# Forming the global attention's combined weight inside the local stage's first turns

## The diff under test

The ten small loads of the global weights are issued between the first and the second image. The block that centres the weights moves into the end of VectorE's second turn of the local pipeline, the block that forms the parts into the end of its third. TensorE forms the product in its second turn, in bank 7. GpSimd's reduction over partitions is gone: TensorE turns the column of 128 partial maxima into a row, VectorE reduces that row to one number, and a product with a column of ones spreads it to 128 partitions.

```diff
@@ sync
             load_x(0)
-            load_x(1)
             for d, s in ((wq2, Wq), (wk2, Wk), (wv2, Wv)):
...
             sp.dma_start(ber[:, :], beta.to_broadcast([128, C])).then_inc(S["glob_weights_loaded"], 16)
+            load_x(1)
@@ gpsimd
-            g.wait_ge(S["product_max_ready"], 1)
-            g.partition_all_reduce(sc[:, 1:2], sc[:, 0:1], 128, bass.bass_isa.ReduceOp.max).then_inc(S["product_max_ready"], 1)
@@ tensor, out_turn(u)
                 if u >= 1:
                     t.wait_ge(S["residual_ready"], u)
+                else:
+                    t.wait_ge(S["product_part_ready"], 1)
@@ tensor, at the end of each turn of the local pipeline
+                if it == 1:
+                    t.wait_ge(S["glob_weights_centred"], 3)
+                    t.matmul(bank[7][:, 0:128], wq2[:, :], wk2[:, :], start=True, stop=True).then_inc(S["glob_products_ready"], 1)
+                    t.transpose(bank[7][:, 128:192], wv2[:, :], cs[0:64, C_ID:C_ID + 64]).then_inc(S["glob_products_ready"], 1)
+                elif it == 2:
+                    t.wait_ge(S["product_max_ready"], 1)
+                    t.matmul(bank[7][0:1, 256:384], sc[:, 0:1], ident, start=True, stop=True).then_inc(S["glob_products_ready"], 1)
+                    t.wait_ge(S["product_max_ready"], 2)
+                    t.matmul(bank[7][:, 448:449], ones[0:1, :], sc[0:1, 3:4], start=True, stop=True).then_inc(S["glob_products_ready"], 1)
@@ tensor, behind the pipeline
-            t.wait_ge(S["glob_weights_centred"], 3)
-            t.wait_ge(S["tokens_t_copied"], UNITS)
-            t.matmul(bank[2][:, 0:128], wq2[:, :], wk2[:, :], start=True, stop=True).then_inc(S["glob_products_ready"], 1)
-            t.transpose(bank[3][:, 0:64], wv2[:, :], cs[0:64, C_ID:C_ID + 64]).then_inc(S["glob_products_ready"], 1)
@@ vector, centre_weights(): the old code, moved; prepare_weights(): the old code but for
+                v.tensor_reduce(sc[:, 0:1], an[:, :], AX.X, ALU.max, apply_absolute_value=True).then_inc(S["product_max_ready"], 1)
+                v.wait_ge(S["glob_products_ready"], 3)
+                ch(v.tensor_reduce(sc[0:1, 3:4], bank[7][0:1, 256:384], AX.X, ALU.max))
+                v.tensor_scalar(sc[0:1, 3:4], sc[0:1, 3:4], 1e-30, None, ALU.max).then_inc(S["product_max_ready"], 1)
+                v.wait_ge(S["glob_products_ready"], 4)
+                ch(v.tensor_copy(sc[:, 1:2], bank[7][:, 448:449]))
@@ vector, at the end of each turn of the local pipeline
+                if it == 1:
+                    centre_weights()
+                elif it == 2:
+                    prepare_weights()
```

More of the change, by code:

```diff
@@ L1020, in split, with centre_weights, prepare_weights @@
                 return v.tensor_tensor(dst[:, :, C:C + n], src[:, :, 0:n], dst[:, :, 0:n], ALU.subtract)
+            def centre_weights():
+                v.wait_ge(S["glob_weights_loaded"], NW2)
+                for wgt in (wq2, wk2, wv2):
+                    for hf in (1, 0):
+                        l = v.tensor_scalar(wgt[:, 64 * hf:64 * hf + 64], wgt[:, 64 * hf:64 * hf + 64], wgt[:, 63:64], None, ALU.subtract)
+                        if hf:
+                            ch(l)
+                    l.then_inc(S["glob_weights_centred"], 1)
+            def prepare_weights():
+                v.wait_ge(S["glob_products_ready"], 2)
+                ch(v.tensor_copy(wvx[:, 0:64], bank[7][:, 128:192]))
+                ch(v.tensor_tensor(wvx[:, 64:66], cs[:, C_ID + 63:C_ID + 65], cs[:, C_ID + 127:C_ID + 129], ALU.add))
+                ch(v.tensor_copy(an[:, :], bank[7][:, 0:128]))
+                v.tensor_reduce(sc[:, 0:1], an[:, :], AX.X, ALU.max, apply_absolute_value=True).then_inc(S["product_max_ready"], 1)
[4 more added lines that the diff above has]
+                ch(v.tensor_copy(sc[:, 1:2], bank[7][:, 448:449]))
+                ch(v.reciprocal(sc[:, 2:3], sc[:, 1:2]))
+                ch(v.tensor_scalar(an[:, :], an[:, :], sc[:, 2:3], None, ALU.mult))
+                for j in range(3):
+                    v.tensor_copy(a3[:, j, :], an[:, :]).then_inc(S["product_part_ready"], 1)
+                    if j < 2:
+                        v.wait_ge(S["product_part_ready"], j + 1)
+                        ch(v.tensor_tensor(an[:, :], an[:, :], a3[:, j, :], ALU.subtract))
             ch(v.memset(o, 0.0))
```

## What the kernel has to compute

```python
h = local_window_attention(x, w1, b1, w2, b2, pos_emb)
n = layernorm(h)
q, k, v = n @ Wq.T, n @ Wk.T, n @ Wv.T
att = softmax(q @ k.T, axis=-1) * D ** -0.5
h = h + att @ v
h = h + experts(layernorm(h), Wr, br, W1, b1, W2, b2, gamma, beta)
```

## The kernel as it stood

| what | value |
|---|---|
| median of 3 runs (lowest to highest) | 1237.11 us (1235.6 to 1240.67) |
| the profiled execution's own time, its span | 1235.23 us, 1233.3 us |
| busy: TensorE, VectorE, ScalarE, GpSimd | 1103.2, 831.2, 706.3, 218.6 us |
| mean granted TensorE clock | 0.962 |
| local stage; weight formed; global stage begins | to 264 us; 264 to 269 us; 270 us |

### One profiled run, no edit

One profiled execution on the slowest core, in us unless ns is written; L12 is line 12 of the kernel. 1 busy time (PEld: TensorE's weight loads), 2 busy tenths in 40 slices (PEclk: granted clock), 3 DMA queues, 4 the chain that ended last, 5 costly groups with the idle time before them and its releaser, 6 DMA issues.

```text
span 1233.3 us, 28433 instructions
## 1 busy us (share of the span) xinstructions
PE 1103.2 (89%) x11605; PEld 677.4 (55%) x11605; DVE 831.2 (67%) x1812; ACT 706.3 (57%) x1583; POOL 218.6 (18%) x258
## 2 busy tenths in 40 slices
PE   4777877749999999999999999999989999999992
PEld 3666656523555555555555555555545554468882
DVE  6688888869666666666676666666676663146785
ACT  3667777612666666656666656656656666535550
POOL 3343433310000000000000000000000000014776
PEclk9899999966999999999999999999999999999996
DMA  9440000010000000000000000000000000001223
GB/s 139 57 55 4 3 3 3 4 35 1 1 1 1 1 1 1 1 2 1 1 1 1 1 1 1 1 1 1 1 1 1 2 1 1 1 1 23 57 60 75
DMA packets 50555, 16.88 MB, mean 14 GB/s; under 512 B 46008, under 2 KB 50168, under 8 KB 50424
## 3 DMA queue, kind: packets, MB, share of 16 engines
q1 hardware_dynamic: 50210, 14.45, 7.4%
q10 hardware_dynamic: 214, 0.60, 0.1%
HBM read 11.76 MB, written 6.49 MB: 15 GB/s over the span
## 4 chain that ended last, share of the span: by engine, by line
PE 74%; DVE 11%; issue 7%; ACT 6%; POOL 1%; ACTq 0%; DVEq 0%; POOLq 0%
PE bank L885 23%; PE bank L874 20%; PE bank L839 10%; DVE scr L1163 3%; PE bank L741 3%; PE bank L932 2%; PE bank L944 2%; PE bank L776 2%; ACT scr L618 2%; PE bank L861 2%; PE bank L973 2%; PE bank L830 2%; PE bank L753 1%; PE bank L726 1%; PE bank L852 1%
## 5 line engine op out<-in xcount | busy, mean ns | idle before, releaser
L658 ACT ACTIVATE scr<-bank,sc 128x320 f32<-128x320 f32 x1000 | 444.3, 535 | 247.5 <-PE bank L874 246.6
L1163 DVE TENSOR_REDUCE scr<-bank 128x1 f32<-128x448 f32 x700 | 401.5, 618 | 229.7 <-PE bank L839 222.9
L874 PE MATMUL bank<-scr,xt 128*128 128x320 f16 x2000 | 362.4, 302 | 4.4 <-ACT scr L658 4.4
L885 PE MATMUL bank<-scr,xv 128*64 128x320 f32 x2000 | 291.0, 437 | 0.0
L874 PEld LDWEIGHTS bank<-scr,xt 128*128 128x128 f16 x2000 | 180.0, 99 | 164.2 <-issue 49.5
L839 PE MATMUL bank<-xt,scr 128*128 128x448 f16 x700 | 228.0, 367 | 4.6 <-DVE scr L1163 1.1
L885 PEld LDWEIGHTS bank<-scr,xv 128*64 128x64 f32 x2000 | 134.8, 136 | 129.6 <-ACT scr L658 22.3
L473 POOL TENSOR_TENSOR ln_s<-ln_s,nhalf 128x5 f32<-128x5 f32 x50 | 58.7, 1175 | 707.0 <-DVE ln_s L1005 683.2
L839 PEld LDWEIGHTS bank<-xt,scr 128*128 128x128 f16 x700 | 69.0, 99 | 62.5 <-DVE scr L1163 31.2
L618 ACT ACTIVATE scr<-bank 32x384 f32<-32x384 f32 x160 | 76.9, 481 | 35.9 <-PE bank L741 32.5
L1088 DVE TENSOR_SCALAR scr<-scr,cs 128x320 f32<-128x320 f32 x160 | 62.0, 416 | 9.0 <-ACT scr L589 8.8
(11 more groups left out here) (173 smaller groups left out, 1148.5 us busy)
## 6 DMA issues: line engine op xcount, KB each, us to landing
scr<-in_x SPq DMA_DIRECT2D x6, 756.0 KB, 7.7
tokens<-scr SPq DMA_DIRECT2D x20, 160.0 KB, 2.1
out<-tokens SPq DMA_DIRECT2D x55, 56.0 KB
scr<-in_x SPq DMA_DIRECT2D x2, 476.0 KB, 7.7
scr<-in_W SPq DMA_DIRECT2D x3, 256.0 KB, 4.6
scr<-in_x SPq DMA_DIRECT2D x2, 280.0 KB, 7.3
cs<-in_cst ACTq DMA_DIRECT2D x1, 530.0 KB, 5.4
wt<-in_wts SPq DMA_DIRECT2D x1, 361.0 KB, 5.1
```

Of the source, the lines that this page charges most:

```text
L658: a.activation(p32[g % NP][:, HF * hf:HF * hf + HF], bank[(2 * g + hf) % 4][:, 0:HF], ACT.Exp, scale=sc[:, 1:2]).then_inc(S["exp_ready"], 1)
L874: l = t.matmul(bank[n % 4][:, 0:HF], xt[:, kt * 128:kt * 128 + 128], q[i % 3][:, HF * hf:HF * hf + HF], start=j == 0, stop=j == 1)
L885: l = t.matmul(bank[4][64 * hf:64 * hf + 64, 0:HF], xv[:, kt, :], p32[s % NP][:, HF * hf:HF * hf + HF], start=k == 0, stop=k == TILES - 1)
L1163: v.tensor_reduce(mxk[i % 2][:, n // NKC, n % NKC:n % NKC + 1], job_bank(idx)[:, 0:KC], AX.X, ALU.max).then_inc(S["job_used"], 1)
```

## Measured

The kernel needs nearly the same time, 0.46% more.

The changed kernel takes 1241.34 us (median; 1236.06 to 1250.14) where the kernel before takes 1235.77 us in the runs beside it (1230.17 to 1240.68). The ratio is 1.0046, with a 95% interval of 1.003 to 1.0063: slower by 5.6 us, a small difference but a clear one.

A forecast was written before the change was run, and what follows sets the result against it. One chain at the handover (nothing starts until the weight's three parts exist) and a latency-bound local fill were taken as bounds: 1237.1 - 4.8 + 4.5, about 1236.8 us; predicted 1236.5 us, range 1231.5 to 1242.5.

The forecast's parts named there:

- The gain at the handover: Local to global attention: the last token copy releases the clearing directly, first query projection near 265.3 us, 4.8 us off the path.
- The late image: Local stage's fill: image 1 waits behind ten small loads, 6.2 us less about 1, so GpSimd's first shift some 5 us late.
- The block that forms the weight, in the third turn: Local stage, third turn: VectorE holds the whole forming chain, 3.8 us plus a second trip to TensorE, say 4.5 us.
- I take 4.5 us as what stays: Local stage's fill: of near 9.5 us at the second unit's scores, TensorE's stall and ScalarE's overlapping copies leave 4.5 us.
- a stall of TensorE of 3.21 us before 45.27 us: Local stage's fill: TensorE stalled while image 2 was arriving; it would now pass that point after the transfer, giving some back.
- The strongest way to be slower: Fill: none of the 9.5 us absorbed, longer gaps lower TensorE's clock, 1243.5 us; slower by over 0.5% had chance 0.13.

The follow-up runs named there:

- bands later: Kernel before with only GpSimd's reordering of the next image's bands (image strips put in window order) two turns later: 1235.22 us against 1236.8, ratio 1.0003.

## Looking back

### Why the prediction was right or wrong

The forecast was no difference, 1236.5 us, as a gain of 4.8 us at the handover against a loss of 4.5 us in the fill of the local stage. The kernel is slower by 0.46%, 5.6 us. The main cause is the late load of image 1. With image 1 issued behind the ten small loads and nothing else changed, the kernel took 1240.26 us against 1235.19 (ratio 1.0036, interval 1.0013 to 1.0059). With the whole change but the small loads issued from ScalarE's queue, so that image 1 is not behind them, it took 1235.41 us (ratio 1.0002). The two ways of taking the difference give about 5 us each. By which path the late load costs them is shown only in part.

**The gain at the handover: right.** The forecast took 4.8 us from the path between the last token copy and the first query projection. The trace shows 6.55 us shrink to 1.89 us, 4.66 us. The stages behind it keep their length but for 1.6 us: from the first projection to the end of the span it is 963.2 us before and 964.7 us after.

**The late image: right in kind, too small.** The forecast had GpSimd's first score shift some 5 us late, from 6.2 us of issue time less 1 us for an emptier queue. It was 7.13 us late (35.39 for 28.26 us), because GpSimd stood 12.81 us for image 1 instead of 5.34. The first issue of image 1 moved by 6.0 us, from 12.84 to 18.84 us. From there to GpSimd's first use it took 15.2 us instead of 14.0. The second half of image 1 now has image 2's transfers close behind it on the same DMA engines (image 2 is issued from 28.78 us, while image 1 lands until 34.00). That they share the engines is argued from these times, not tested.

**The block that forms the weight, in the third turn: right.** The forecast gave it 4.5 us; VectorE spent 4.8 us on it, from 38.64 to 43.48 us. With the small loads on ScalarE's queue, the block inside the turns put the second unit's scores 5.5 us later than the block at the handover did (38.76 for 33.30 us). The time did not gain from the move: 1235.41 us with it and 1234.22 us without, intervals of about 0.2% on each. So what the handover gives back and what the block costs in the local stage cancel, within some 3 us.

**"I take 4.5 us as what stays": this step failed.** The forecast summed 9.5 us of delay at the second unit and let 5 us of it vanish. Measured, about 10 us stayed: 5.6 us of loss and 4.66 us of gain at the handover that did not show make 10.2 us. The two parts alone say the same. The late load, 6.0 us at the second unit, cost 5.1 us of time. The block, 5.5 us at the second unit, cost 1.2 us of time although the handover had become shorter by 5.0 us in that pair, so about all of it stayed; each of these costs is uncertain by some 3 us. The profiled executions agree for the whole change: the delay was 11.3 us at the second unit, 6.9 at the third, 8.4 at the fourth and 9.5 us at the last token copy, and 9.50 - 4.66 = 4.84 us at the first query projection.

The forecast's reason was a stall of TensorE of 3.21 us before 45.27 us, laid to image 2 still arriving, which would be passed later. Most of it lay behind that transfer, for the DMA engines fell quiet near 42.5 us and TensorE stood from 42.06 to 45.27. Still, that stall did shrink. With the order of the loads alone changed, TensorE stopped at the same place of its stream, with 24 of 40 products left, for 0.83 us, and the DMA engines were idle then:

```profile
49.36 0.86 PE L753 MATMUL bank<-scr 128*32 128x128 f32 x24 [0.83 <-issue]
```

But it was not a gain that stays. In the same trace TensorE stopped for 1.97 us at 31.23 us and for 1.34 us at 56.49 us, at places where it had not stopped before. In the changed kernel a stop of 3.03 us stands inside the second unit's scores, in front of 34.23 us. TensorE has such a stop about once a turn. Up to 90 us those of over 1 us sum to 3.21 + 1.36 + 1.68 + 3.26 + 1.32 = 10.8 us before and to 3.03 + 2.42 + 1.86 + 2.23 = 9.5 us after, where one stop fewer has come by then.

**The strongest way to be slower was the one that happened.** It named nothing absorbed and a lower granted clock, at 1243.5 us; its sum without the clock is 1241.8 us. Between 30 and 60 us the clock was 0.72 after and 0.89 before. What that costs in time is not shown: with the small loads on ScalarE's queue the same move of the block lowered it from 0.89 to 0.78, and the time changed by 1.2 us.

**How the late image costs** is settled in part. In a kernel with the late image and the weight still formed at the handover, moving GpSimd's reordering two turns back brought the ratio from 1.0036 to 1.0005: the in-order wait in front of the first shift is the likely carrier, although the two intervals overlap and the two runs stand beside different executions of the kernel before. In the changed kernel the same edit did not help (1.0031): the first shift came at 25.15 us, but a stall of TensorE of 3.31 us then stood in front of the product that the block needs, and VectorE waited 3.71 us inside the block. Two things stay open. The changed kernel's delay grew from 6.9 us at the third unit to 10.6 us at the last; behind the second unit its turns vary from 9.6 to 14.4 us within one trace, and one trace of each kernel does not part this from scatter. And in the one profiled execution of the kernel with only the loads reordered, the delay of 6.0 us was gone by the first query projection (269.67 us, 270.12 before), while 5.0 us were lost at the start of the experts' stage, where the clock was 0.58 from 1080 to 1100 us and 0.91 before. So the 5 us that the late load costs are shown by the times of ten executions; that they are the fill's delay carried to the end is shown for the changed kernel's trace alone.

### What to carry to other kernels

Small loads are cheap in bytes and dear in issue time: ten of them, under 0.2 MB in all, held the queue for 6 us, and the image behind them on that queue was issued 6.0 us later. Issued from the queue of an engine that stood idle, they no longer cost time (1.0002 instead of 1.0046). Work that is moved from a drained handover into the fill of a pipeline is not free there: here it cost about what it saved. Whether a place behind the engine's urgent work, and not in front of it, would keep the gain was not tested. And when a wait is predicted to hide another one, look at what sets the place of that other one: here TensorE's stalls belong to its instruction stream, so that one shrank and others came. Last, take the size of a small effect from many executions: a single trace shows where time can go, and here one of them put it in another stage.

### What the runs showed of the hardware

TensorE stops at fixed places of its instruction stream. In the local stage of these two kernels it stood about once in 11 us, mostly for 1.1 to 2.6 us with nothing to wait for, and for 3.0 to 3.3 us at stops inside or right behind image transfers. Four of these stops, one behind the other, in TensorE's timeline of the kernel after:

```profile
74.17 0.53 PE L738 MATMUL bank<-scr,cs 128*32 128x48 f32 x28 [1.86 <-issue]
...
85.47 0.79 PE L738 MATMUL bank<-scr,cs 128*32 128x48 f32 x53 [2.23 <-issue]
...
95.76 1.05 PE L738 MATMUL bank<-scr,cs 128*32 128x48 f32 x78 [1.22 <-issue]
...
106.06 1.31 PE L738 MATMUL bank<-scr,cs 128*32 128x48 f32 x103 [1.21 <-issue]
```

The count is what is left of a group of 128 products after the stop: 28, 53, 78, 103. From turn to turn the stop comes 25 products earlier, so it keeps a distance in instructions and not in time. In the kernel before the counts run 21, 46, 71, 96, 121 in the same way. Kernels with the same TensorE program stop at the same places, at other times. The profile also has DMA queues of kind "instruction", which moved 92 packets of 1.51 MB and 39 of 0.32 MB. Two parts of the DMA view, first the window 41 to 46 us of the kernel before in 40 slices (busy tenths and rate), then the window 28 to 36 us of the kernel after (packets, MB, share):

```profile
DMA  9999999999893101000000000000000000000000
GB/s 154 147 145 142 158 143 133 147 117 118 86 249 27 11 9 11 11 16 14 0 0 0 2 7 5 0 0 0 0 0 0 0 0 0 0 0 0 0 0 0
```

```profile
q1 hardware_dynamic: 5179, 1.15, 138.3%
q8 instruction: 1, 0.02, 1.2%
```

In the first, the engines go quiet near 42.5 us while TensorE stands until 45.27; in the second, they are full throughout, with 5179 small packets of image rows beside one instruction packet, and TensorE stands 3.03 us. That the stops wait for the instruction stream is inferred from their even distance in instructions. Full DMA engines go with longer ones. At the place with 24 of 40 products left, in kernels with the same TensorE program, the stop took 3.21 us (kernel before) and 2.18 us (its bands later) while an image was arriving, and 0.83 us (loads reordered) and 0.79 us (that, with the bands later) with the DMA engines quiet. At the place with 46 of 128 left it took 3.26 and 3.13 us at the end of an image's transfer and 1.75 and 1.76 us (bands later, with and without the loads reordered) with quiet engines. That the one makes the other is not tested by itself, and the first view shows that it isn't simply so. The Trainium skill says in "Runtime: NRT & Kernel Launch", section "Instruction fetch mechanics", that an engine's sequencer fetches its instructions over a DMA queue of its own, in blocks, and that the cost of crossing from one block to the next is mostly hidden. This trace agrees that instructions come over queues apart from the data; if these stops are such crossings, it does not agree that the cost is hidden, with 1.1 to 3.3 us at a stop.

The granted clock fell behind the longer gaps of the fill. In the kernel after TensorE was busy for 1.08 us of the stretch from 30 to 33 us, 1.27 us of the next and not at all from 36 to 39 us; the granted clock was 1.00, 0.50 and 0.50 there, stayed at 0.50 until 48 us and was 1.00 again from 51 us. The same group of two products took 1.27 us at 42.57 us and 0.70 us at 53.87 us in the kernel after:

```profile
42.57 1.27 PE L713 MATMUL bank<-xw,wt 128*128 128x320 f32 x2
...
53.87 0.70 PE L713 MATMUL bank<-xw,wt 128*128 128x320 f32 x2
```

The durations are near those of the two levels, 1.2 and 2.4 GHz; ahead of the first of them TensorE had stood 4.20 us for VectorE's partial maxima.
